# Second routing: one token tile at a place of the order of work, where two went together

### Which function is being tuned?

```
xn = _layernorm(x, axis=-1)
s = _L1_attn_ref(xn, ...)                 # 16 heads, ALiBi, causal
logits = xt @ gate_w.T + gate_b
top_v, top_i = jax.lax.top_k(logits, 2)
act = h0 * silu(h1)                       # h0, h1: xt through w0, w1 of each expert
out_all = einsum(act, w2) + b2
out = (softmax(top_v) * out_all[top_i]).sum(axis=1)
x = x + s * silu(out)
```

### What does the change do?

Before, a pair of tiles stood at each place: four transfers back to back, and GpSimd waited ahead of the pair until all earlier transfers had landed. After, each tile has a place of its own, and ahead of each tile GpSimd waits until the two transfers of the tile before have landed.

```diff
-    NB - 2: sends(0, *2 * (0,), *2 * (15,), *2 * (19,), *2 * (24,)),
-    NB - 1: merged(routed(1, (12, 13, 15, 16), 18, (20, 21, 22), 23, 24, 26), sends(8, *2 * (0,), *2 * (14,), *2 * (18,), *2 * (25,))),
-    NB: merged(routed(2, (13, 14, 15, 16), 17, (20, 21, 22), 25, 26, 27), sends(16, *2 * (0,), *2 * (7,), *2 * (17,), *2 * (23,))),
-    ROUTE1: merged(routed(3, (8, 9, 10, 11), 13, (15, 16, 17), 18, 19, 21), sends(24, *2 * (4,), *2 * (10,)), sends(28, *4 * (18,))),
+    NB - 2: sends(0, 0, 3, 6, 9, 16, 19, 24, 30),
+    NB - 1: merged(routed(1, (12, 13, 15, 16), 18, (20, 21, 22), 23, 24, 26), sends(8, 0, 3, 6, 9, 16, 19, 24, 30)),
+    NB: merged(routed(2, (13, 14, 15, 16), 17, (20, 21, 22), 25, 26, 27), sends(16, 0, 4, 7, 9, 16, 18, 21, 24)),
+    ROUTE1: merged(routed(3, (8, 9, 10, 11), 13, (15, 16, 17), 18, 19, 21), sends(24, 4, 7, 10, 12), sends(28, 18, 19, 21, 23)),
...
     def send_pool(pool, g, t):
         if t == GROUPS1[g][0]:
             pool.wait_ge(sems["slots"], g + 1)
-        if t % 2 == 0 and t > 0:
+        if t > 0:

             pool.wait_ge(sems["sent"], 16 * TOP * t)
         for i in range(TOP):
             pool.indirect_dma_start(...).then_inc(sems["sent"], 16)
```

### Where does the old version spend its time?

The page is one execution under the profiler, slowest core; times in us unless marked ns, Lnnn a source line. Parts: engine busy times, 40 slices in busy tenths (PEclk is TensorE's granted clock), DMA queues, the critical chain, the costliest instruction groups (busy, mean ns, idle before and its releaser), DMA issues. The chain is left out here.

```text
span 1184.5 us, 22917 instructions
## 1 busy us (share of the span) xinstructions
PE 1009.6 (85%) x7465; PEld 544.6 (46%) x7466; DVE 784.8 (66%) x2434; ACT 647.7 (55%) x1252; POOL 578.1 (49%) x670
## 2 busy tenths in 40 slices
PE   4848899999989898878978778868999898889887
PEld 2612289433423333333423344436889544445443
DVE  5597833678778888877766865573444487677641
ACT  1205732566667676655666644444444576567575
POOL 5276400237455564647688886741000444635564
PEclk8668999999989999998999978788999899899789
DMA  5853456743223241403324132344888454344221
GB/s 144 219 148 88 144 152 202 222 104 84 62 46 99 46 99 39 96 3 81 80 69 100 44 96 53 73 115 135 244 244 249 98 133 98 88 111 105 68 56 45
DMA packets 121865, 129.81 MB, mean 110 GB/s; under 512 B 13921, under 2 KB 104865, under 8 KB 121537
## 3 DMA queue, kind: packets, MB, share of 16 engines
q1 hardware_dynamic: 115184, 115.37, 37.3%
q0 software_dynamic: 6144, 12.60, 4.2%
q10 hardware_dynamic: 432, 0.52, 0.2%
HBM read 82.54 MB, written 52.35 MB: 114 GB/s over the span
## 5 line engine op out<-in xcount | busy, mean ns | idle before, releaser
L777 ACT ACTIVATE a_probs<-ps_banks 128x512 f32<-128x512 f32 x512 | 278.3, 599 | 129.2 <-PE ps_banks L588 112.0
L588 PE MATMUL ps_banks<-q_strip,k_strip 53*128 53x512 bf16 (+3 forms) x1024 | 284.3, 359 | 70.9 <-DVE a_neg_max L888 26.8
L888 DVE TENSOR_REDUCE a_neg_max<-ps_banks 128x1 f32<-128x512 f32 x448 | 283.7, 682 | 64.7 <-PE ps_banks L595 60.0
L595 PE MATMUL ps_banks<-k_strip,q_strip 51*128 51x512 bf16 (+3 forms) x1024 | 292.9, 367 | 24.7 <-DVE a_neg_max L885 18.6
L894 DVE CUSTOM_DVE_ANT_0 a_masked<-ps_banks,mask_wide 128x384 bf16<-128x384 f32 (+3 forms) x512 | 223.9, 487 | 87.8 <-PE ps_banks L595 74.9
L779 ACT ACTIVATE a_probs<-ps_banks 128x512 f32<-128x512 f32 x256 | 144.1, 600 | 91.4 <-PE ps_banks L546 70.3
L1078 POOL DMA_INDIRECT tokens<-made,at x96 | 93.4, 973 | 173.8 <-DMA made<-work 125.5
L588 PEld LDWEIGHTS ps_banks<-q_strip,k_strip 53*128 53x128 bf16 x1024 | 73.7, 96 | 164.0 <-issue 56.0
L629 PE MATMUL ps_banks<-a_probs,v_aug 128*32 128x512 f32 x1024 | 141.6, 626 | 0.5 <-ACT a_o_strip L784 0.2
L595 PEld LDWEIGHTS ps_banks<-k_strip,q_strip 51*128 51x128 bf16 x1024 | 73.6, 96 | 133.5 <-ACT a_probs L777 61.2
L545 PE MATMUL ps_banks<-mask_kq,ident_halves 64*128 64x256 bf16 (+1 forms) x320 | 81.9, 268 | 0.0
(11 more groups left out here) (258 smaller groups left out, 1743.5 us busy)
## 6 DMA issues: line engine op xcount, KB each, us to landing
work<-in_pack SPq DMA_DIRECT2D x39, 450.0 KB, 3.5
q_rows<-a_q_parts SPq DMA_DIRECT2D x96, 128.0 KB
k_rows<-a_k_parts SPq DMA_DIRECT2D x96, 128.0 KB
q_strip<-q_rows SPq DMA_DIRECT2D x64, 192.0 KB
k_strip<-k_rows SPq DMA_DIRECT2D x64, 192.0 KB
work<-in_w SPq DMA_DIRECT2D x32, 256.0 KB, 3.1
sent<-in_zeros SPq DMA_DIRECT2D x14, 512.0 KB, 8.4
work<-sent SPq DMA_DIRECT2D x55, 128.0 KB, 3.3
```

Source lines behind the costliest of these rows:

```text
L588: mm = pe.matmul(sbank[:, at:at + hi - lo], k_now[rows(js, ROW_END), slot, kt * P:(kt + 1) * P], q_now[rows(js, ROW_END), slot, lo:hi], st ...
L595: mm = pe.matmul(mbank[:, at:at + hi - lo], q_next[rows(jm, ROW_SHIFT), slot, qt * P:(qt + 1) * P], k_next[rows(jm, ROW_SHIFT), slot, lo:h ...
L777: act.activation(probs[si // 4 % 2][:, si % 4, :], bank, ACT.Exp).then_inc(sems["probs"], 1)
L888: dve.tensor_reduce(neg_max[:, half, qt, hd:hd + 1], bank, AX.X, ALU.max, negate=True).then_inc(sems["max_out"], 1)
```

### How fast was the old version?

| | us |
|---|---|
| median of 3 runs | 1183.01 |
| lowest, highest | 1182.95, 1190.82 |
| profiled execution, its own time | 1186.34 |
| profiled execution, span | 1184.5 |
| GpSimd (POOL) busy in it | 578.1 (49%) |
| TensorE (PE) matmuls busy in it | 1009.6 (85%) |
| the 64 transfers of line 2011, busy on POOL | 62.9 |

### Faster or slower?

The kernel now needs 1.1% more time.

The changed kernel takes 1198.04 us (median of 10 runs, 1196.35 to 1204.16) against 1185.19 us for the kernel before beside it (10 runs, 1180.46 to 1197.17): 1.011 times as long, 95% interval 1.0077 to 1.0143, so about 13 us slower. The profiled execution took 1198.5 us, its span is 1196.6 us.

What follows compares the result with a forecast made beforehand. The prediction took TensorE to bound the kernel on the whole, fed by the sends where batch 9 ends. It summed 1183 + 4 (last four tiles) + 1 (further landing waits) = 1188 us, range 1180 to 1197.

Steps and rivals of the forecast that it cites:

- The last four tiles come later by 4 us, bounds -1 and +7: End of batch 9: four rounds of two transfers, three waits of 3 us, last issue about 4 us later than before.
- The experts start later by as much as the last landing comes later: Where batch 9 ends: TensorE waits for the sorted rows, so every microsecond of later last landing moves the experts later.
- Fifteen further landing waits, partly covered by other steps, cost about 1 us: Batches 6 to 9: further landing waits can delay norms and splits, counted as +1 us.
- small waits for the sends: Batches 6 to 9: the waits of the sends sum to only 9.2 + 7.9 us, so little can be given back.
- the landing of a tile for a constant of 1.3 to 4 us: Last four tiles: each wait for a landing put between 1.3 and 4.0 us, taken as 3 us.
- On the whole TensorE bounds the kernel: Whole kernel: TensorE is the bound, but where batch 9 ends it is fed by the sends, having waited 4.18 us.
- 1188 us, 1180 to 1197: Whole kernel: forecast time and range, from 1183 + 4 + 1, with 0.80 for within 1%.
- a chance of 0.14: Whole kernel: the chance given to the changed kernel being slower by over 1%.

### Why was the prediction wrong?

The main cause of the measured 13 us: at the edges of batches 6 and 7 and of 7 and 8 the changed kernel sends one tile at place 30, just behind GpSimd's last sum of a batch, and the next tile at place 0 of the next batch. GpSimd waits 6.50 and 6.62 us there for the first tile to land, while SyncE stores tokens and loads the strips of q and k. GpSimd sets the pace in these batches, so the waits lengthen them. With just these two waits taken out, and every place and every other wait of the change kept, GpSimd's time for batches 7 and 8 went from 155.0 to 142.5 us, and the kernel took 1.0012 times the time of the kernel before (0.998 to 1.0045), where the full change took 1.011 times.

Point by point:

- The last four tiles come later by 4 us, bounds -1 and +7: held within its bounds, at half the size. They took 14.8 us from first to last issue in place of 12.6. The three landing waits were 1.53, 3.75 (beside the loads of expert weights) and 1.53 us; I had taken 3 for all.
- The experts start later by as much as the last landing comes later: held. TensorE started them at 823.09 us of the span, 4.4 us after the last issue began, and at 808.56, 4.6 us after it, before. But most of the delay was there before the last four tiles began: counted from the first send, the experts started 9.9 us later, and only 2.2 of this lies in those tiles.
- Fifteen further landing waits, partly covered by other steps, cost about 1 us: this is the step that failed. (There are sixteen more, 31 in place of 15.) In the stretch of batches 7 and 8 the landing waits went from 0.9 to 16.2 us, and the stretch from 136.7 to 155.0 us. Part was won back: batch 6 was 6.3 us shorter (2.5 of this is a tile that went over to batch 7), and between batch 8 and the last four tiles it was 4.1 us less, where GpSimd waited less for the slots of the last group (4.4 us in place of 7.2). So in place of +1 us this term was +7.7 us by the start of the experts. And it was not the number of waits: with the sixteen further ones taken out and the new places kept, the kernel still took 1.0124 times the time of before. It was two waits at the edges of the batches.
- Behind it stand two readings. The first: I took GpSimd for an engine with room, by its 49% of the span and by its small waits for the sends. In batch 7 before the change (67.2 us) its timeline has 0.6 us of idle time beside issue gaps (5.8) and the wait for the landing of gathered rows (1.9): it set the pace. Small waits meant that it was full, not that waits were cheap. With 13.4 us of plain GpSimd work added to the kernel before, and no transfer touched, the kernel took 1.0186 times as long. The second: I took the landing of a tile for a constant of 1.3 to 4 us. It was 2.5 us from the last issue to the next where the DMA engines were quiet, and 7.45 us at the edge of two batches. That SyncE's loads make the difference is read from where the long waits stand; no run moved the loads.
- "On the whole TensorE bounds the kernel": true of the sum (its matmuls fill 85% of the span), not of this stretch, where added GpSimd work shows in the kernel's time.
- "1188 us, 1180 to 1197": the measured 1198.04 lies above it, and what came was slower by just over 1% (1.011, 1.0077 to 1.0143), to which I had given a chance of 0.14.

The two parts of the change don't add up. The new places with the old waits took 1.0124 times the time of before, the new waits with the old places 1.0157 times, both together 1.011. With new places the tiles are spread so that a wait ahead of every tile is mostly over when it comes; with old places the second tile of each pair waits the whole landing, and at place 0 of each batch through the strip loads. What remains costly in the change as made is the pair of neighbours across each of the two edges, which waits under either rule.

My first theory after the result, that TensorE loses the time waiting for y, the normed tokens that GpSimd makes in its step ln1, was wrong. With the edge waits out TensorE still waited 11.1 us for y (12.1 in the changed kernel) at no loss, and with work added to GpSimd it waited 0.4 us for y at a loss of about 20 us. The wait showed where the lateness came to light, not what it cost.

Not settled: why the added 13.4 us of GpSimd work cost about 20 us, of which 10.9 lie between the first send and the experts. Nor was it followed up why the kernel with the two tiles at place 26 in place of 30 keeps 0.37% over the kernel before. TensorE's granted clock, as a mean over batch 7, was 1.00 before, 0.87 in the changed kernel and 0.95 with the edge waits out; whether a part of what the waits cost goes through it was not parted from the waits.

### What carries over to other kernels?

An engine with a low mean share can still set the pace in one stage: look for a stretch in which its timeline has no idle time but issue gaps, and count each new wait there in full. A wait for a transfer just issued was three times as long beside another queue's burst (7.45 us in place of 2.5), so look at the other queues before giving it a place, and at what starts their bursts: here the same GpSimd step that stands ahead of the send. Moving two of the 32 tiles by four places gave back two thirds of the 13 us, and letting two tiles be under way together at two places gave back all of it within the noise. And the wait that another engine shows (here TensorE's for y) is to be tested by an experiment before it is taken for the loss.

### What did the runs show of the hardware?

A 128-row indirect transfer of 64 KB holds GpSimd for 0.96 us, and the next starts 1.26 us after its start. A tile of two such transfers landed so that the next send could start 2.5 us after the start of its last issue with quiet DMA engines, 4.7 us after it beside the expert weights' loads (82.2% of the DMA engines' time, 417 packets), and 7.45 us beside the strip loads (65.6%, 1390 packets), in the same kernel. Four transfers issued back to back beside those strip loads (610.93 to 615.85 us in the run with the edge wait out) held up nothing on GpSimd: its next wait for a landing came 42 us later, and was 1.8 us.
